# A graph layer on one core: the last column's rows fetched by SyncE, the last turn cut at 256 columns, the first turn's gathers in another order

### Which function is being tuned?

```python
# x (100000, 64) f32; src, dst (25000,) int32, dst sorted; edge_attr (25000, 64)
h = maximum(layernorm(x), 0)
z = concatenate([h[dst], h[src], edge_attr], axis=1)            # 25000 x 192
signal = softplus(batchnorm(z @ W_core.T + b_core))             # batchnorm over all 25000 edges
gate = sigmoid(batchnorm(z @ W_filter.T + b_filter))
out = x + h + segment_sum(gate * signal, dst)                   # 100000 x 64
```

### What was edited?

The 40 edges of the last column have 80 ends. Their row numbers are loaded into one partition (`column_idx`); SyncE, in the looped turns 4 to 43, reads two of them into registers in each turn and copies the two rows of x to a DRAM buffer (`column_rows`), which one DMA later brings into the ring. GpSimd leaves out its two gathers of that column. The last turn is cut into 256 columns and 168 (one full column and the 40 edges). In the first turn GpSimd gathers the dst side of all four columns, then waits for the src numbers, then gathers the src side.

```diff
+    KEPT = (G - 1) * P
+    FIRST = (G - 2) * P
+    WIDTH = P + LONG
...
+            def move_edge(t):
+                if isinstance(t.i, int):
+                    return
+                edge_at = bass.ds(t.linear(RING, RING * t.shift + t.j - RING), 1)
+                _, rows = nc.values_load_multi_w_load_instructions(
+                    column_idx[0:1, edge_at, :].rearrange("o e s -> o (e s)"), engines=[mybir.EngineType.SP], ...)
+                for side, row in enumerate(rows):
+                    sp.dma_start(column_rows[edge_at, side * D:(side + 1) * D], x[bass.ds(row, 1), :]).then_inc(
+                        column_moved, 16)
...
             def turn(t):
                 store_kept(t.back(RING))
                 store(t.back(RING))
                 loads(t)
+                move_edge(t)
+                if t.is_number(2):
+                    sp.wait_ge(column_listed, 2 * 16)
...
-            run_turns(sp, turn, LOOPED, TURNS + RING - 2)
+            run_turns(sp, turn, LOOPED, TURNS - 1)
+            sp.wait_ge(column_moved, 16 * 2 * LONG)
+            wait_turn(sp, turned, Turn(sp, 0, TURNS - 1).back(RING))
+            sp.dma_start(ends[0:LONG, 0, G - 1].rearrange("p s d -> p (s d)"), column_rows[:]).then_inc(column_loaded, 16)
...
+                if t.is_number(0):
+                    for tile in range(G):
+                        gather(tile, 0)
+                    pool.wait_ge(src_loaded, IDX_LOADED)
+                    for tile in range(G):
+                        gather(tile, 1)
+                else:
+                    for tile in range(G - 1 if t.is_number(TURNS - 1) else G):
+                        for side in range(2):
+                            gather(tile, side)
...
-            pe.wait_ge(gathered[last.j], last.count(16 * 2 * G) - 2 * 16)
-            for tile in range(G - 1):
+            pe.wait_ge(gathered[last.j], last.count(16 * 2 * G) - 4 * 16)
+            for tile in range(G - 2):
...
             pe.wait_ge(end_gathered, 2 * 16)
-            nc.tensor.transpose(end_turned_ps[:, 0:LONG], ends[0:LONG, last.j, G - 1].rearrange("p s d -> p (s d)"),
+            nc.tensor.transpose(end_turned_ps[:, 0:P], ends[:, last.j, G - 2].rearrange("p s d -> p (s d)"), ident[:])
+            pe.wait_ge(column_loaded, 16)
+            nc.tensor.transpose(end_turned_ps[:, P:WIDTH], ends[0:LONG, last.j, G - 1].rearrange("p s d -> p (s d)"),
                                 ident[0:LONG, 0:LONG]).then_inc(end_turned, 1)
```

More of the change, by code:

```diff
@@ L110, in gnn_layer @@
     STEP = 10
-    FIRST = (G - 1) * P
+    KEPT = (G - 1) * P
+    FIRST = (G - 2) * P
+    WIDTH = P + LONG
     HEAD = 2
@@ L185, in gnn_layer @@
         ends = sb("ends", [P, RING, G, 2, D])
+        column_idx = sb("column_idx", [1, LONG, 2], I32)
         edge = sb("edge", [P, RING, G, D])
@@ L227, in banks @@
             return [ctx.enter_context(nc.psum_tensor(f"{name}{b}", shape, F32)) for b in range(2)]
+        column_rows = nc.dram_tensor("column_rows", [LONG, 2 * D], F32).ap()
         y_keep = nc.dram_tensor("y_keep", [D, TURNS * G * P], F32).ap()
@@ L301, in gnn_layer @@
         end_gathered = sem("end_gathered")
+        column_listed = sem("column_listed")
+        column_moved = sem("column_moved")
+        column_loaded = sem("column_loaded")
         end_turned = sem("end_turned")
@@ L357, in gnn_layer @@
         LATE = TURNS - 2
-        CONST_LOADED = 16 * (6 + 6 + 2 + 2)
+        assert LOOPED // RING * RING - RING == LONG
+        CONST_LOADED = 16 * (6 + 6 + 2 + 1)
         IDX_LOADED = 16 * 2
@@ L400, in store_kept @@
                 wait_turn(sp, y_kept, t)
-                edges = FIRST if t.is_number(TURNS - 1) else G * P
+                edges = KEPT if t.is_number(TURNS - 1) else G * P
                 sp.dma_start(y_keep[:, bass.ds(t.at(G * P), edges)], keep_t[:, t.j % 2, 0:edges]).then_inc(
@@ L406, in load_kept @@
                 wait_turn(sp, keep_turned, t.back(RING))
-                edges = FIRST if t.is_number(TURNS - 1) else G * P
+                edges = KEPT if t.is_number(TURNS - 1) else G * P
                 sp.dma_start(kept[0:D, t.j, 0:edges], y_keep[:, bass.ds(t.at(G * P), edges)]).then_inc(
                     keep_loaded[t.j], 16)
+            def move_edge(t):
[3 more added lines that the diff above has]
+                _, rows = nc.values_load_multi_w_load_instructions(
+                    column_idx[0:1, edge_at, :].rearrange("o e s -> o (e s)"), engines=[mybir.EngineType.SP], min_val=0,
+                    max_val=N - 1, skip_runtime_bounds_check_because="each is the row of a node")
+                for side, row in enumerate(rows):
+                    sp.dma_start(column_rows[edge_at, side * D:(side + 1) * D], x[bass.ds(row, 1), :]).then_inc(
+                        column_moved, 16)
             def turn(t):
@@ L435, in small_loads @@
                 sp.wait_ge(ends_set, 1)
+                sp.dma_start(idx[0:LONG, 0, END:EDGE_COLS], long_rows(dst)[:, END:EDGE_COLS],
+                             allow_slow_non_contiguous=True).then_inc(const_loaded, 16)
                 for k, table in enumerate((dst, src)):
-                    sp.dma_start(idx[0:LONG, k, END:EDGE_COLS], long_rows(table)[:, END:EDGE_COLS],
-                                 allow_slow_non_contiguous=True).then_inc(const_loaded, 16)
-            run_turns(sp, turn, LOOPED, TURNS + RING - 2)
+                    sp.dma_start(column_idx[0:1, :, k], long_rows(table)[:, END:EDGE_COLS].rearrange("p o -> o p"),
+                                 allow_slow_non_contiguous=True).then_inc(column_listed, 16)
+            run_turns(sp, turn, LOOPED, TURNS - 1)
+            sp.wait_ge(column_moved, 16 * 2 * LONG)
+            wait_turn(sp, turned, Turn(sp, 0, TURNS - 1).back(RING))
+            sp.dma_start(ends[0:LONG, 0, G - 1].rearrange("p s d -> p (s d)"), column_rows[:]).then_inc(column_loaded, 16)
+            for k in range(TURNS - 1, TURNS + RING - 2):
+                turn(Turn(sp, 0, k))
             wait_turn(sp, y_ready, Turn(sp, 0, NODE_TURNS - 1), PIECES)
@@ L471, in _ @@
             nc.gpsimd.memset(next_first[:], int(BIG)).then_inc(pads_set, 1)
-            nc.gpsimd.memset(pre[:, (TURNS - 1) * G * P + FIRST + LONG:], 0.0).then_inc(pads_set, 1)
+            nc.gpsimd.memset(pre[:, (TURNS - 1) * G * P + FIRST + WIDTH:], 0.0).then_inc(pads_set, 1)
             nc.gpsimd.memset(real[:], 0.0).then_inc(mean_cleared, 1)
@@ L503, in gathers, with gather @@
                     pool.sem_inc(waited, 1)
[L504 to L515, removed]
+                def gather(tile, side):
+                    landed = end_gathered if t.is_number(TURNS - 1) and tile == G - 2 else gathered[t.j]
+                    at = t.j * G + tile
+                    index = idx[:, side, at:at + 1] if early else gather_idx[:, t.j, side, tile:tile + 1]
+                    pool.indirect_dma_start(
+                        out=ends[:, t.j, tile, side, :], out_offset=None, in_=x,
+                        in_offset=bass.IndirectOffsetOnAxis(ap=index, axis=0),
+                    ).then_inc(landed, 16)
+                if t.is_number(0):
[8 more added lines that the diff above has]
+                            gather(tile, side)
             run_turns(pool, gathers, TURNS, TURNS)
@@ L691, in _ @@
             root_ends(late)
-            first, end = slice(0, FIRST), slice(FIRST, FIRST + LONG)
+            first, end = slice(0, FIRST), slice(FIRST, FIRST + WIDTH)
             b = last.j % 2
@@ L703, in _ @@
             act.wait_ge(end_turned, 1)
-            nc.scalar.copy(ends_t[:, b, end], end_turned_ps[:, 0:LONG]).then_inc(end_copied, 1)
+            nc.scalar.copy(ends_t[:, b, end], end_turned_ps[:, 0:WIDTH]).then_inc(end_copied, 1)
             wait_turn(act, h_ready, last.back(2))
@@ L708, in _ @@
             act.wait_ge(end_centred, 1)
-            nc.scalar.activation(ends_sq[:, end], end_centred_ps[:, 0:LONG], ACT.Square).then_inc(end_squared, 1)
+            nc.scalar.activation(ends_sq[:, end], end_centred_ps[:, 0:WIDTH], ACT.Square).then_inc(end_squared, 1)
             wait_turn(act, ln_ready, last)
@@ L712, in _ @@
             act.wait_ge(end_var, 1)
-            nc.scalar.activation(ends_ln[:, end], end_var_ps[:, 0:LONG], ACT.Ln, bias=eps[:], scale=1.0).then_inc(end_ln, 1)
+            nc.scalar.activation(ends_ln[:, end], end_var_ps[:, 0:WIDTH], ACT.Ln, bias=eps[:], scale=1.0).then_inc(end_ln, 1)
             act.wait_ge(end_ln, 1)
@@ L720, in _ @@
             act.wait_ge(end_multiplied, 1)
-            nc.scalar.activation(pre[:, last_pre + FIRST:last_pre + FIRST + LONG], end_pre_ps[:, 0:LONG], ACT.Identity,
+            nc.scalar.activation(pre[:, last_pre + FIRST:last_pre + FIRST + WIDTH], end_pre_ps[:, 0:WIDTH], ACT.Identity,
                                  bias=bias[:], scale=1.0).then_inc(end_pre, 1)
@@ L883, in _ @@
             centre(late)
-            first, end = slice(0, FIRST), slice(FIRST, FIRST + LONG)
```

(24 more changed lines are left out.)

### What does the profiler show before the change?

How to read it: one execution, slowest core, us unless ns; L and a number is a source line. 1 busy time by engine, 2 the same in 40 slices (tenths; PEclk the granted TensorE clock), 3 DMA queues, 4 the chain that set the end, 5 groups by cost and what they waited for, 6 DMA issues and landing times. The chain is left out here.

```text
span 769.1 us, 8715 instructions
## 1 busy us (share of the span) xinstructions
PE 376.0 (49%) x1190; PEld 224.9 (29%) x1190; DVE 563.7 (73%) x1206; ACT 387.7 (50%) x885; POOL 564.5 (73%) x610
## 2 busy tenths in 40 slices
PE   1465556666555455555566655755333333333310
PEld 0233333333333233333333332433222222222200
DVE  2889888999989899998899997576455445554540
ACT  1445455544544444454555445478655665556610
POOL 6777777777777777777777777537777777777774
PEclk9887887888988888878878889955555555555555
DMA  6155555555545555555555544312111111111000
GB/s 174 40 168 170 171 169 169 166 164 167 170 140 166 155 157 169 170 169 170 170 168 164 168 141 111 94 43 67 48 51 53 53 53 47 54 53 53 28 23 13
DMA packets 48907, 89.94 MB, mean 117 GB/s; under 512 B 14803, under 2 KB 22021, under 8 KB 48895
## 3 DMA queue, kind: packets, MB, share of 16 engines
q1 hardware_dynamic: 29736, 70.59, 28.6%
q0 software_dynamic: 18960, 19.10, 11.4%
q10 hardware_dynamic: 199, 0.13, 0.1%
HBM read 51.52 MB, written 38.41 MB: 117 GB/s over the span
## 5 line engine op out<-in xcount | busy, mean ns | idle before, releaser
L512 POOL DMA_INDIRECT ends<-in_x,gather_idx x360 | 339.6, 943 | 109.7 <-issue 109.7
L558 POOL DMA_INDIRECT out<-edge,scatter_idx x156 | 151.2, 969 | 62.4 <-issue 35.4
L823 PE MATMUL turned_ps<-ident,ends 128*128 128x128 f32 x192 | 41.1, 353 | 191.6 <-DMA ends<-in_x,gather_idx 177.9
L664 ACT ACTIVATE node_ln<-node_var,eps 128x17 f32<-128x17 f32 x46 | 14.3, 310 | 158.7 <-DVE node_var L1066 158.7
L823 PEld LDWEIGHTS turned_ps<-ident,ends 128*128 128x128 f32 x192 | 26.8, 176 | 202.1 <-issue 151.2
L1100 DVE SCALAR_TENSOR_TENSOR row_ps<-node_y,row_ps 128x448 f32<-128x448 f32 x138 | 74.5, 540 | 12.2
L840 PE MATMUL var_ps<-ends_sq,mean_of 128*128 128x512 f32 x96 | 77.0, 898 | 1.0 <-ACT ends_sq L656 1.0
L1109 DVE TENSOR_TENSOR node_y<-row_ps,nodes 128x448 f32<-128x448 f32 x138 | 73.5, 532 | 3.2
L939 PE MATMUL turned_ps<-ident,ends_t 128*128 128x128 f32 x194 | 53.9, 434 | 44.3 <-ACT ends_t L740 39.4
L845 PE MATMUL pre_ps<-edge_t,wt_edge 128*128 128x256 f32 x192 | 74.5, 530 | 0.8 <-ACT pre L641 0.8
L1245 DVE COPY scatter_idx<-run_idx 128x4 int32 (+1 forms) x48 | 8.2, 171 | 89.4 <-DMA out<-edge,scatter_idx 89.4
(11 more groups left out here) (183 smaller groups left out, 791.0 us busy)
## 6 DMA issues: line engine op xcount, KB each, us to landing
nodes<-in_x SPq DMA_DIRECT2D x45, 544.0 KB
out<-node_y SPq DMA_DIRECT2D x45, 544.0 KB, 3.1
y_keep<-keep_t SPq DMA_DIRECT2D x48, 128.0 KB, 2.3
nodes<-y_keep SPq DMA_DIRECT2D x48, 128.0 KB, 2.6
ends<-in_x,gather_idx POOLq DMA_INDIRECT x360, 2.3
edge<-in_edge_attr SPq DMA_DIRECT2D x48, 88.0 KB
out<-edge,scatter_idx POOLq DMA_INDIRECT x195, 2.2
edge<-in_edge_attr SPq DMA_DIRECT2D x49, 40.0 KB
```

Of the source, the lines that this page charges most:

```text
L512: pool.indirect_dma_start(out=ends[0:rows, t.j, tile, side, :], out_offset=None, in_=x, in_offset=bass.IndirectOffsetOnAxis(ap=index, axis=0),
L558: pool.indirect_dma_start(out=out, out_offset=index, in_=value[:, t.j, tile, :], in_offset=None).then_inc(scattered[t.j], 16)
L823: last = nc.tensor.transpose(turned_ps[b][:, tile * P:(tile + 1) * P], ends[:, t.j, tile].rearrange("p s d -> p (s d)"), ident[:])
```

### How fast was the old version?

| | |
|---|---|
| median of 3 runs | 770.02 us (770.0 to 770.25) |
| profiled execution, its own time | 770.87 us |
| its span in the trace | 769.1 us |
| mean granted TensorE clock | 0.722 |
| busy: GpSimd (POOL), VectorE (DVE), ScalarE (ACT), TensorE (PE) | 73%, 73%, 50%, 49% |
| gathers from the second turn of the ring on, GpSimd | 360, mean 943 ns |
| scatters, GpSimd, line 558 | 156, mean 969 ns |

### Did it help?

The kernel needs nearly the same time, 0.39% less.

| | median | range | ratio to before, 95% interval |
|---|---|---|---|
| before (6 executions) | 770.01 us | 769.47 to 770.25 | |
| after (6 executions) | 766.88 us | 766.27 to 768.13 | 0.9961 [0.9948, 0.9974] |

The ratio comes with the measurement and is not the quotient of the two medians, which is 0.9959 here. The profiled execution of after is the longest of its six: 768.13 us, with a span of 766.4 us. Its details are read with that in mind.

What follows compares the result with a forecast made beforehand. It took GpSimd's stream of gathers to bound the kernel. Of 4.0 us moved in the stream (1.5 start, 2.5 end), 2.97 us would arrive; with 0.4 us more the sum was 3.4 us, giving 766.6 us, range 765.3 to 768.4.

Steps and rivals of the forecast that it cites:

- The start, 1.5 us: First turn: with the four dst gathers first, the second gather's 1.81 us wait for src numbers becomes 0.3, saving 1.5 us.
- every turn is in step with GpSimd's stream: Middle of the first stage: gathers come 1.24 us apart, and VectorE waits for the gathered rows' norm in all 18 turns.
- The two gathers fewer, 2.5 us: End of GpSimd's stream: two gathers of 1.24 us go, moving the stream's end another 2.5 us earlier.
- The first part 2.97 us earlier: Last turn: its first part starts at 490.55 instead of 493.52, set by TensorE's own order, a gain of 2.97 us.
- The rest of the last turn, 0.4 us: Last turn: first part's steps a third narrower, second part's 128 columns wider, total work the same; estimated 0.4 us more gain.
- SyncE off the path: Looped turns: SyncE's 80 copies and register reads cost its queue a few microseconds in a turn of ten, off the path.
- The case against it: SyncE delays stores and loads 0.3 us in each of 40 turns, adding 12 us; slower by over 0.2% had 0.05.

### Why was the prediction right about the time, and where its steps were wrong?

The time was forecast at 766.6 us within 765.3 to 768.4, and measured at 766.88, where the kernel before took 770.01. **The main cause is that two parts add up: the new order of the first turn's gathers, and the split of the last turn at 256 columns.** With the order alone the kernel took 768.20 us (0.9978 of before, 1.7 us off); with the order put back in the changed kernel 0.18% was lost; with the split put back 0.17% was lost. 1.7 us and 1.3 us make the 3.0 us. By the medians instead of the ratios the order is worth 1.5 to 1.9 us and the split 0.9 to 1.9 us; each ratio has an interval of about 0.1% to either side. The third part, the column's rows by SyncE, brought nothing that shows: with the two gathers given back to GpSimd and no copies the ratio was 0.9960 against 0.9961.

**The start, 1.5 us: right.** The prediction's sum took this much from gathering four dst sides before the first src side. The second gather moved from 6.41 to 4.86 us, and the stream kept its pace of one gather in 1.24 us, so this arrives at the other end: the transposes of turn 46 (the turns count from 0 to 48) began at 474.57 us where they had begun at 475.99, 1.42 us earlier. The claim that every turn is in step with GpSimd's stream holds: from 300 to 480 us TensorE waited for the gathers in each of the 18 turns, before and after.

**The two gathers fewer, 2.5 us: wrong in what they do.** They did end the stream earlier: the last gather starts at 489.43 where it started at 493.39, 3.96 us with the start's gain. But the prediction took the earlier start of the last turn's first part from these 2.5 us. The two removed were the last in line and served only the 40 edges, which TensorE took up at 497.98 before, behind its other work. What makes the first part need fewer gathers is the split: it moves the third column into the second part. The kernel with the split, in which GpSimd fetched the last column again, shows it: its last gather started at 491.77, no loss shows in its time, and no engine waited for that gather.

**The first part 2.97 us earlier: wrong in the profiled execution.** That TensorE's own order and not the gathers would set this start was right: the last turn's first transposes followed the turn before without a wait, where they had waited 1.47 us. But the start was forecast at 490.55, by TensorE's own order shifted by 1.5 us; it came at 493.42, 0.10 us earlier than before. TensorE was late, though its gathers were early. TensorE's timeline around turn 46, before:
```profile
475.99 0.63 PE L823 MATMUL turned_ps<-ident,ends 128*128 128x128 f32 x4 [3.98 <-DMA ends<-in_x,gather_idx]
476.45 1.02 PE L840 MATMUL var_ps<-ends_sq,mean_of 128*128 128x512 f32 x2
477.31 1.03 PE L845 MATMUL pre_ps<-edge_t,wt_edge 128*128 128x256 f32 x4
478.18 1.02 PE L859 MATMUL pre_ps<-ends_h,wt_nodes 128*128 128x512 f32 x2
479.04 1.02 PE L832 MATMUL centred_ps<-ends_t,centre_of 128*128 128x512 f32 x2
...
486.59 0.60 PE L823 MATMUL turned_ps<-ident,ends 128*128 128x128 f32 x4
```
and after:
```profile
474.57 1.08 PE L861 MATMUL turned_ps<-ident,ends 128*128 128x128 f32 x4 [5.79 <-DMA ends<-in_x,gather_idx]
475.45 1.91 PE L878 MATMUL var_ps<-ends_sq,mean_of 128*128 128x512 f32 x2
477.16 1.91 PE L883 MATMUL pre_ps<-edge_t,wt_edge 128*128 128x256 f32 x4
478.87 1.91 PE L897 MATMUL pre_ps<-ends_h,wt_nodes 128*128 128x512 f32 x2
480.57 1.07 PE L870 MATMUL centred_ps<-ends_t,centre_of 128*128 128x512 f32 x2
...
488.12 0.60 PE L861 MATMUL turned_ps<-ident,ends 128*128 128x128 f32 x4
```
The first three groups behind the transposes take 1.02 us before and 1.91 us after, with the same matmuls. The two levels are 2.4 and 1.2 GHz; TensorE had stood idle 3.98 us ahead of this turn before, and 5.79 us after. The length of that idle time alone does not decide it: with the order alone the first of these groups took 1.92 us behind only 2.65 us of idle. A lead of 1.42 us at the transposes has become a delay of 1.53 us at 480.57, and turn 47 inherits it (488.12 against 486.59). The granted clock of the stretches shows the same, before (columns: us, busy time and instructions of PE, PEld, DVE, ACT, POOL, then clock, DMA share, GB/s):
```profile
475.00:482.00 7.00, 5.17 (x17) 2.87 (x18) 4.13 (x10) 4.09 (x10) 5.35 (x6) 1.00 0.47 136
482.00:493.00 11.00, 8.53 (x32) 4.79 (x31) 7.50 (x15) 5.82 (x11) 8.38 (x9) 1.00 0.50 140
493.00:503.00 10.00, 7.77 (x23) 4.07 (x24) 3.19 (x8) 3.93 (x11) 1.93 (x3) 0.74 0.10 20
```
and after:
```profile
475.00:482.00 7.00, 6.64 (x14) 3.35 (x12) 3.32 (x9) 3.70 (x10) 5.17 (x7) 0.60 0.46 135
482.00:493.00 11.00, 8.79 (x33) 5.20 (x34) 7.29 (x14) 5.03 (x11) 7.46 (x8) 1.00 0.51 136
493.00:503.00 10.00, 6.40 (x29) 3.64 (x27) 5.30 (x18) 5.86 (x15) 0.00 (x0) 1.00 0.10 23
```
After, the clock is 0.60 in turn 46 and 1.00 in the last turn; before, 1.00 in turn 46 and 0.74 in the last turn. The sum left the clock out altogether; in this execution it moved TensorE by 2.95 us against before, as much as the whole gain forecast for this step. That the clock follows TensorE's recent activity is what the Trainium skill says (TensorE: Matmul & The Clock Gate, section "What's actually happening"). The traces here agree, in that with the new order alone, behind a wait of 1.32 us, the clock in the last turn was 0.74, and 0.98 when the wait before it was filled with five matmuls.

**The rest of the last turn, 0.4 us: mis-sized.** The sum gave the narrower first part 0.4 us. From the last turn's first transpose to the first scatter it took 17.20 us before (493.52 to 510.72) and 14.60 us after (493.42 to 508.02), 2.60 us less. With the split and the full clock it was 14.6 us in all three profiles that had the split. With the cut at 384 it was 15.1 to 15.6 us where TensorE had hardly stood still (in the changed kernel with the cut put back to 384, and in the two kernels in which five added matmuls filled the wait before the last turn), and 17.1 to 17.2 us where it had waited 1.3 to 1.5 us and the clock was 0.74. So, by one profile of each, the narrower cut alone is worth 0.5 to 1.0 us, a little over the 0.4 forecast, and keeping the clock another 1.5 to 2.1 us in executions that would have lost it. The measured 1.3 us of the split lies between; that it is a mixture of such executions would fit. The twelve executions with the order alone do fall into eight from 767.66 to 768.77 us and four from 769.54 to 770.30 us, and the traced one, with the wait and the lower clock, is the slowest. But only one execution of each kernel has a trace, and the mixture is not shown.

**SyncE off the path: right.** The case against it was that SyncE's copies would delay the stores and loads behind them and add 12 us. In a looped turn its rows in the trace of after are
```profile
306.39 0.40 SPq L402 DMA_DIRECT2D out<-node_y  x1
306.99 0.36 SPq L386 DMA_DIRECT2D nodes<-in_x  x1
307.55 0.69 SPq L391 DMA_DIRECT2D edge<-in_edge_attr  x1
308.43 0.32 SPq L394 DMA_DIRECT2D edge<-in_edge_attr  x1
309.78 1.36 SPq L428 DMA_DIRECT2D column_rows<-in_x  x2
311.79 0.52 SPq L410 DMA_DIRECT2D y_keep<-keep_t  x1
316.21 0.39 SPq L402 DMA_DIRECT2D out<-node_y  x1
```
The two copies end at 311.14, the store of the kept rows follows at 311.79, and from 312.31 to 316.21 nothing is issued, so there is room left in the turn. The 12 us did not come, and with the copies and without them the ratio was the same (0.9978 at the old cut, 0.9961 and 0.9960 at the new one).

So the sum of 3.4 us came out near the measured 3.1 us with one right term, one term credited to the wrong part, and two errors about TensorE that offset each other in the profiled execution (2.70 us off at the first scatter): the last turn began 2.87 us later than forecast, and took 2.2 us less than forecast. That these two offset each other is luck; nothing in the sum had reasoned it.

### What carries over to other kernels?

A stall at the start of the engine that sets the pace can be worth nearly its full length at the end: here 1.81 us of waiting became the usual 0.30 us at the first turn, and 1.4 to 1.7 us arrived 500 us later. Before taking work from that engine's tail, ask who waits for the tail: here regrouping what the next engine has to wait for paid 1.3 us, and removing two gathers paid nothing that shows. A wait and a clock seen in one profile need not be those of the median execution: filling the wait that one profile showed shortened the stretch behind it by 2 us in a profile, and gained nothing in the median.

### What did the runs show that was not expected?

Which turns of TensorE run at the lower clock wanders within one execution. Before, each stretch of 10 us from 400 to 470 us shows a granted clock of 0.83 or 0.84; after, the stretches from 420 to 480 us alternate between 0.66 to 0.69 and 0.99 to 1.00, and the matmul groups behind the transposes of turn 46 take 1.91 us where they took 1.02 us. But both patterns stand in both profiles: before, the clock goes up and down between 0.67 and 0.94 from 340 to 390 us, and after, it is 0.83 from 360 to 420 us. So it is not shown that moving the gathers by 1.4 us changed it; what counted was where the pattern stood when the last turns came. With the gathers pacing the stage it costs nothing in the middle (they wait for nothing but their own issue, before and after); in turn 46 it turned TensorE's lead of 1.42 us into a delay of 1.53 us. Reading the two registers for SyncE's copies took 0.65 us at the median each turn:
```profile
L424 SPq TENSOR_LOAD <-column_idx x40: 637/648/696, 38.2 to 427.9; - x40
```
